# Local attention in 64-key by 32-query products, with scaling on ScalarE and the bias as a weight row

### Which function is being tuned?

```python
def shift_tokens(t):                       # second half of the channels moves by one token
    a, s = split(t, 2, -1); s = pad(s, one token)[:, :-1]; return concatenate([a, s], -1)

def local_attention(q, k, v):              # 16 heads of 64, windows of 32 queries
    # each window of 32 queries sees its own 32 keys and the 32 keys before them
    sim = einsum('bhwie,bhwje->bhwij', bq, look(bk)) * 8.0
    attn = softmax(where(mask, -max, sim), -1)
    return einsum('bhwij,bhwje->bhwie', attn, look(bv))

def attn_layer(x, Wqkv, qs, ksc, Wo):      # q, k: l2norm, scale, rotary
    ...; return local_attention(q, k, v) @ Wo

def ffn_layer(x, g, bln, W1, b1, W2, b2):
    xn = (x - mu) / sqrt(var + 1e-05) * g + bln
    a, gate = split(xn @ W1 + b1, 2, -1)
    return a * gelu(gate) @ W2 + b2

for i in range(6):
    x = attn_layer(shift_tokens(x), ...) + x
    x = ffn_layer(shift_tokens(x), ...) + x
```

### Which lines change?

Attend works on 64 keys by 32 queries: for each head and window one product, of the right pair of 32-key blocks. Windows with an odd number in their tile read V as it lies, those with an even number read a second copy VW, in which the blocks stand one further and which four DMAs fill. PW holds the placed probabilities; there are no bands with zeros. Four products that follow each other use two row halves and two column halves of the array. The result goes to the bank SP (which the similarities use too) in two halves of four blocks, each evicted by one ScalarE operation. The normalising of the feed-forward's layer norm moves from VectorE to ScalarE, with a shift of -mean times the inverse deviation that GpSimd works out; b2 is a row of W2 against a row of ones in U. YT and YC have two buffers each, and the lists of all engines are put in a new order: the last chunk of v and the projection among them.

```diff
@@ SyncE
-            def band(t, half, w, kt, v, column): ...   # 7 and 8 DMAs an item
+            def place(t, half, w, to, parity):         # 8 and 8 DMAs an item
+                sp.dma_start(PW[WIN * to:WIN * to + WIN, t, parity, :, :],
+                             PT[WIN * w:WIN * w + WIN, t, half, :, :]).then_inc(pw_in[t], 16)
+            def values(m):
...
+                sp.wait_ge(v_evac, 4 * m + 4)
+                sp.wait_ge(zeroed, 5)
+                after(sp, ot_mm, 2 * m)
+                for w in (0, 2):
+                    sp.dma_start(VW[WIN * w:WIN * w + WIN, :, :], V[WIN * w:WIN * w + WIN, m % 2, :, :]
+                                 ).then_inc(vw_in, 16)
+                sp.dma_start(VW[WIN * 3:WIN * 4, :, :], V[WIN:WIN * 2, m % 2, :, :]).then_inc(vw_in, 16)
+                sp.dma_start(VW[WIN:WIN * 2, 1, :], V[WIN * 3:WIN * 4, m % 2, 0, :]).then_inc(vw_in, 16)
@@ TensorE, step(n) after the change
+                turn_y(n)
+                turn(n - 1, 0)
+                qkv(n, 0)
+                turn(n - 1, 1)
+                qkv(n, 1)
+                turn(n - 1, 2)
+                turn(n - 1, 3)
+                shifted(n - 3)
+                qkv(n, 2)
+                sims(n - 1, 0)
+                qkv(n, 3)
+                turn(n - 1, 4)
+                turn(n - 1, 5)
+                ffn_out_mm(n - 4)
+                attend(n - 2, 0)
+                turn(n - 1, 6)
+                qkv(n, 4)
+                turn(n - 1, 7)
+                attend(n - 2, 1)
+                qkv(n, 5)
+                qkv(n - 1, 11)
+                sims(n - 1, 1)
+                turn_xn(n - 3)
+                qkv(n, 6)
+                qkv(n, 7)
+                qkv(n, 8)
+                ffn_in_mm(n - 3, 0)
+                ffn_in_mm(n - 3, 1)
+                qkv(n, 9)
+                qkv(n, 10)
+                ffn_in_mm(n - 3, 2)
+                project(n - 2)
@@ TensorE, attend
+                if r == 0:
+                    pe.wait_ge(pw_in[0], 16 * 8 * (m + 1))
+                    pe.wait_ge(pw_in[1], 16 * 8 * (m + 1))
+                    pe.wait_ge(vw_in, 16 * 4 * (m + 1))
+                    if live(m + 1):
+                        pe.wait_ge(s_shifted, 2 * m + 3)
                 else:
+                    pe.wait_ge(ot_evac, 2 * m + 1)
+                for j in range(BLK // 2):
+                    for t in range(TILES):
+                        for parity in range(2):
+                            for a in range(2):
+                                h = 2 * (BLK // 2 * r + j) + a
+                                i = a * BLK + BLK // 2 * r + j
+                                for g in range(2):
+                                    rows = slice(DH * g, DH * g + DH)
+                                    v = V[rows, m % 2, t, h * DH:(h + 1) * DH] if parity else \
+                                        VW[rows, t, h * DH:(h + 1) * DH]
+                                    c = j * P + t * DH + parity * WIN
+                                    last = mm(OB[g][DH * a:DH * a + DH, c:c + WIN], v, PW[rows, t, parity, i, :],
+                                              start=True, stop=True)
@@ ScalarE
+            def normalize_xs(q):
...
+                for t in range(TILES):
+                    last = f(XN[:, t, :], XS[:, t, :], ACT.Identity, bias=NMR[:, t:t + 1], scale=RV[:, t:t + 1])
             def evac_o(m, r):
...
+                to = OTS[:, BLK // 2 * r:BLK // 2 * (r + 1), :]
+                f(to.rearrange("p j (t g c) -> p g (j t) c", t=TILES, g=2), 
+                  SP[:, :, :, :], ACT.Copy).then_inc(ot_evac, 1)
@@ VectorE: normalize_xs and add_b2 leave; step(n) after the change
+                rope(n, 0)
+                rope(n, 1)
+                squares_sum(n, 0)
+                rope(n, 2)
+                maxima(n - 1, 0)
+                shifts(n - 1, 0)
+                stats(n - 3)
+                add_ffn(n - 4)
+                rope(n, 3)
+                squares_sum(n, 1)
+                rope(n, 4)
+                sums(n - 1, 0)
+                squares_sum(n, 2)
+                squares_sum(n, 3)
+                inverse_sums(n - 1, 0)
+                squares_sum(n, 4)
+                maxima(n - 1, 1)
+                shifts(n - 1, 1)
+                rope(n, 5)
+                sums(n - 1, 1)
+                inverse_sums(n - 1, 1)
+                squares_sum(n, 5)
+                gated(n - 3, 0)
+                gated(n - 3, 1)
+                squares_sum(n, 6)
+                squares_sum(n, 7)
+                turned(n - 1, 0)
+                gated(n - 3, 2)
+                inverse_norms(n)
+                rope(n, 6)
+                rope(n, 7)
+                turned(n - 1, 1)
+                add_heads(n - 2)
@@ GpSimd, inverse_deviation
+                ts(NMR[:, :], MV[:, :, 0], -1.0, None, ALU.mult).then_inc(nm_done, 1)
                 power(RV[:, :], MV[:, :, 1], var_eps, q, rv_done)
...
+                tt(NMR[:, :], NMR[:, :], RV[:, :], ALU.mult).then_inc(nmr_done, 1)
```

More of the change, by code:

```diff
@@ L26 @@
 FC = [(0, 128), (128, 128), (256, FF - 256)]
+ONE = FF - 256
 CH = 512
@@ L31 @@
 QK_SCALE = 8.0
-CHUNKS = [(0, 0), (0, 1), (0, 2), (0, 3), (1, 0), (0, 4), (0, 5), (1, 4), (1, 1), (1, 5), (1, 2), (1, 3)]
+CHUNKS = [(0, 0), (0, 1), (0, 2), (0, 3), (1, 0), (0, 4), (0, 5), (1, 1), (1, 4), (1, 2), (1, 3), (1, 5)]
+KBS = (0, 1, 0, 1, 0, 1, 1, 0, 1, 0, 1, 0)
 ROPES = [c for c in CHUNKS if c[1] < 4]
@@ L36 @@
 T2S = 6
-TURNS = (0, 1, 0, 1, 0, 1, 1, 0)
 SQS = 4
@@ L81, in flamingo_kernel @@
         Y = sb("Y", [P, NB * TILES, D])
-        YT = sb("YT", [P, SEQ])
+        YT = sb("YT", [P, 2, SEQ])
         SQ = sb("SQ", [P, SQS, CH])
@@ L97, in flamingo_kernel @@
         PT = sb("PT", [P, TILES, 2, HEADS, WIN])
-        BAND = [sb("BAND0", [P, NWT + 1, HEADS, WIN]), sb("BAND1", [P, NWT, HEADS, WIN])]
+        PW = sb("PW", [P, TILES, 2, HEADS, WIN])
+        VW = sb("VW", [P, TILES, INNER])
         OTS = sb("OTS", [P, BLK, SEQ])
-        YC = sb("YC", [P, TILES, D])
-        YCB = sb("YCB", [P, TILES, D])
+        YC = sb("YC", [P, 2, TILES, D])
         XS = sb("XS", [P, TILES, D])
@@ L107, in flamingo_kernel @@
         RV = sb("RV", [P, TILES])
+        NMR = sb("NMR", [P, TILES])
         G1 = sb("G1", [P, 2, SEQ])
@@ L119, in flamingo_kernel @@
         XNs = [XN, XS]
-        CTs = [YC, YCB]
+        CTs = [YC[:, 0, :, :], YC[:, 1, :, :]]
         XCT = [OTS[:, 2 * i:2 * i + 2, :].rearrange("p a n -> p (a n)") for i in range(2)]
@@ L128, in flamingo_kernel @@
         FP = [SP[:, i, :, :].rearrange("p k n -> p (k n)") for i in range(2)]
+        OB = FP
         M0 = bank("M0", [P, CH])
@@ L164, in flamingo_kernel @@
         chunk_mm = sem("chunk_mm")
+        v3_mm = sem("v3_mm")
         v_evac = sem("v_evac")
@@ L185, in flamingo_kernel @@
         p_turned = sem("p_turned")
-        band_in = [sem("band_in0"), sem("band_in1")]
+        pw_in = [sem("pw_in0"), sem("pw_in1")]
+        vw_in = sem("vw_in")
         pj_mm = sem("pj_mm")
@@ L196, in flamingo_kernel @@
         rv_done = sem("rv_done")
+        nm_done = sem("nm_done")
+        nmr_done = sem("nmr_done")
         xn_ready = sem("xn_ready")
@@ L272, in load_ffn @@
                     sp.dma_start(W2[0:fn, l % 2, c, :], w2[l, f0:f0 + fn, :]).then_inc(ffn_in, 16)
+                sp.dma_start(W2[ONE:ONE + 1, l % 2, 2, :], b2[l:l + 1, :]).then_inc(ffn_in, 16)
             for l in range(2):
@@ L281, in _, with places @@
                     sp.wait_ge(wo_in, 16)
[L282 to L288, removed]
+                    sp.wait_ge(ffn_in, 16 * 5)
+            def place(t, half, w, to, parity):
+                sp.dma_start(PW[WIN * to:WIN * to + WIN, t, parity, :, :],
+                             PT[WIN * w:WIN * w + WIN, t, half, :, :]).then_inc(pw_in[t], 16)
+            def places(m, t):
                 sp.wait_ge(p_turned, 2 * m + t + 1)
                 if t == 0:
[L291 to L294, removed]
+                    after(sp, ot_mm, 2 * m)
                 for w in range(NWT):
-                    band(t, 1, w, t, w, w)
-                for w in range(1, NWT):
-                    band(t, 0, w, t, w - 1, w)
+                    place(t, 1, w, w, w % 2)
+                    place(t, 0, w, w + 1 if w % 2 == 0 else w - 1, w % 2)
+            def values(m):
+                if not live(m):
+                    return
+                sp.wait_ge(v_evac, 4 * m + 4)
+                sp.wait_ge(zeroed, 5)
+                after(sp, ot_mm, 2 * m)
+                for w in (0, 2):
[3 more added lines that the diff above has]
+                sp.dma_start(VW[WIN:WIN * 2, 1, :], V[WIN * 3:WIN * 4, m % 2, 0, :]).then_inc(vw_in, 16)
+            values(0)
             for m in range(NBL):
-                bands(m, 0)
-                bands(m, 1)
+                places(m, 0)
+                places(m, 1)
+                values(m + 1)
                 l = m // NB + 1
@@ L306, in _ @@
```

(146 more changed lines are left out.)

51 lines of the change are left out of this document (3 added, 48 removed).

### Where does the old version spend its time?

The page is one execution under the profiler, slowest core; times in us unless marked ns, Lnnn a source line. Parts: engine busy times, 40 slices in busy tenths (PEclk is TensorE's granted clock), DMA queues, the critical chain, the costliest instruction groups (busy, mean ns, idle before and its releaser), DMA issues.

```text
span 1676.7 us, 51581 instructions
## 1 busy us (share of the span) xinstructions
PE 1562.2 (93%) x21440; PEld 1103.7 (66%) x21440; DVE 1508.7 (90%) x2396; ACT 1079.4 (64%) x1851; POOL 1121.5 (67%) x1019
## 2 busy tenths in 40 slices
PE   3579999999999999999999999999999999999985
PEld 2336677677667767676676766676677677666764
DVE  3688999999999999999999999999999999999962
ACT  2356766766676666677666666666766666676651
POOL 1277677677667767766776776677677677667750
PEclk9899999999999999999999999999999999999998
DMA  6001111112112111211211221111122111111111
GB/s 207 0 22 29 26 46 28 26 37 50 39 42 58 38 25 41 59 38 43 56 26 25 55 57 38 48 39 26 38 58 53 38 36 38 26 28 45 27 26 48
DMA packets 53348, 70.75 MB, mean 42 GB/s; under 512 B 14846, under 2 KB 25852, under 8 KB 53116
## 3 DMA queue, kind: packets, MB, share of 16 engines
q1 hardware_dynamic: 53116, 67.44, 16.2%
HBM read 19.16 MB, written 1.05 MB: 12 GB/s over the span
## 4 chain that ended last, share of the span: by engine, by line
PE 63%; DVE 20%; issue 7%; ACT 5%; POOL 1%; SPq 1%; DMA 0%; DVEq 0%; POOLq 0%
PE KB L429 25%; PE M L501 10%; PE TQ L445 8%; PE M L535 6%; DVE XN L876 4%; DVE NMX L883 4%; PE M L548 4%; PE SP L462 3%; DVE PB L892 3%; DVE YCB L921 2%; PE TQ L486 2%; PE TQ L488 2%; ACT PB L676 2%; DVE T L843 2%; DVE T L840 2%
## 5 line engine op out<-in xcount | busy, mean ns | idle before, releaser
L1007 POOL TENSOR_TENSOR T<-T 128x512 f32<-128x512 f32 x384 | 483.1, 1275 | 260.7 <-DVE T L843 260.7
L429 PE MATMUL KB<-Wqkv,YT 128*128 128x512 f32 x1152 | 572.3, 606 | 30.3 <-ACT V L684 21.0
L1018 POOL TENSOR_TENSOR T<-T,RN 128x512 f32<-128x512 f32 x384 | 388.9, 1045 | 17.9 <-DVE RN L813 17.9
L692 ACT ACTIVATE SQ<-KB 128x512 f32<-128x512 f32 x384 | 228.9, 596 | 140.0 <-PE KB L429 137.9
L840 DVE TENSOR_TENSOR T<-KB,TA 128x512 f32<-128x512 f32 x384 | 258.8, 674 | 55.7 <-ACT SQ L692 54.3
L429 PEld LDWEIGHTS KB<-Wqkv,YT 128*128 128x128 f32 x1152 | 193.9, 191 | 164.2 <-issue 76.5
L993 POOL TENSOR_TENSOR PB<-PB,RS 128x1024 f32<-128x1024 f32 x96 | 182.7, 1903 | 129.2 <-DVE RS L905 129.2
L843 DVE TENSOR_TENSOR T<-KB,TB 128x512 f32<-128x512 f32 x384 | 260.2, 678 | 0.0
L854 DVE TENSOR_REDUCE SSQ<-SQ 128x8 f32<-128x512 f32 x384 | 249.4, 669 | 7.5 <-ACT SQ L692 2.5
L445 PEld LDWEIGHTS TQ<-ident,T 128*128 128x128 f32 x1536 | 177.0, 141 | 99.5 <-issue 88.5
L445 PE MATMUL TQ<-ident,T 128*128 128x128 f32 x1536 | 222.4, 277 | 5.5 <-issue 3.5
(11 more groups left out here) (85 smaller groups left out, 2150.6 us busy)
## 6 DMA issues: line engine op xcount, KB each, us to landing
BAND<-PT SPq DMA_DIRECT2D x720, 64.0 KB, 2.0
Wqkv<-in_L_ffn_Wqkv SPq DMA_DIRECT2D x18, 512.0 KB, 4.0
Wo<-in_L_ffn_Wo SPq DMA_DIRECT2D x6, 512.0 KB, 4.5
W<-in_L_ffn_W SPq DMA_DIRECT2D x6, 341.0 KB
W<-in_L_ffn_W SPq DMA_DIRECT2D x12, 64.0 KB
out<-Y SPq DMA_DIRECT2D x1, 768.0 KB, 4.2
B<-in_L_ffn_b SPq DMA_DIRECT2D x1, 384.0 KB, 3.0
out<-Y SPq DMA_DIRECT2D x1, 256.0 KB, 3.9
```

What stands on the lines that cost most here:

```text
L429: mm(KB[(i + 1) % 2][:, :], YT[:, t * P:(t + 1) * P], Wqkv[:, layer(n) % 2, c * CH:(c + 1) * CH], start=True, stop=True).then_inc(chunk_mm, 1)
L692: f(SQ[:, i % SQS, :], KB[(k + 1) % 2][:, :], ACT.Square).then_inc(sq_done, 1)
L1007: tt(v, v, T2[:, (8 * n + i) % T2S, :], ALU.add).then_inc(added, 1)
L1018: tt(v, v, wide(r.rearrange("p (h a) -> p h a", a=1), 2, DH), ALU.mult).then_inc(qk_ready, 1)
```

### How long did it take before?

| what | value |
|---|---|
| time, median of 3 | 1678.61 us |
| profiled execution: time, span | 1678.49 us, 1676.7 us |
| granted TensorE clock, mean | 0.99 |
| busy share of the span: TensorE, VectorE | 93%, 90% |
| busy share of the span: ScalarE, GpSimd | 64%, 67% |
| the chain that ended last: TensorE, VectorE, issue, ScalarE | 63%, 20%, 7%, 5% |
| the share of 16 DMA engines | 16.2% |

### What was expected?

TensorE (busy 312 of 320 us) and VectorE (304) were taken as the bounds; with VectorE's floor at about 27 us, TensorE's round falls 1.8 us to some 30.5, 86 us over 48 rounds, giving 1,590 us, range 1,530 to 1,645.

### Did it help?

Change in run time: +2.3%.

The changed kernel takes 1717.47 us (median of 4 runs, 1715.91 to 1717.98) against 1678.3 us for the kernel before: a ratio of 1.0229, 95% interval 1.0211 to 1.0246. It is slower, and lies above the range of the prediction. The profiled execution has a span of 1715.9 us; of before it was 1676.7 us.

What follows compares the result with a forecast made beforehand.

Steps and rivals of the forecast that it cites:

- the forecast 5%: Whole kernel: predicted 1,590 us, where the kernel before takes 1678.3 us.
- the forecast gain of 1.8 us a round: Steady rounds of about 32 us: TensorE's round falls to some 30.5 us, 86 us over 48 rounds.
- VectorE falls clearly: Steady rounds: normalising (2.42 us) and bias addition (1.42 us) leave VectorE, so its floor goes to about 27 us a round.
- TensorE comes to about 29.5 us plus one of waits: some 30.5 us a round: TensorE's steady round: pieces of about 31 us, attend falling from 5.0 to 3.4 us, plus one us of waits.
- At that pace attend takes 3.0 us ... I take about 27 ns, 3.4 us: Attend on TensorE: 128 products at sims' 23 ns take 3.0 us, at 40 ns 5 us; 27 ns assumed.
- The nearest row: Sims in the earlier profile, used to price attend: 64 products as 128 records in 1.48 us, 23 ns a product.
- The count of products: Attend on TensorE: the new form needs 128 products for the old 32, taken as 3.4 us for 5.0.
- The strongest way to a slower end: Attend: products don't overlap (6.5 us), shared-bank waits add 1 us a round; about 1,720 us; chance of any slower result 0.07.
- The extra transfers have a round of slack: DMA transfers: sixteen placements and four V copies replace fifteen bands, with a round of slack.

### Why was the prediction wrong?

The main cause of the measured outcome: TensorE now sets the round, and it runs out of instructions. A DMA queue brings them in blocks of 256. The new attend is 512 TensorE instructions an item, in two groups that run in 2.0 us each, where the old one had 128 for the whole item; with the sims there are four groups of about 256 instructions in a round, and no two blocks began to arrive closer than 3.2 us. Moving the block edges alone, by 107 instructions that only wait, took the kernel from 1672.1 to 1807.9 us; at most 11.5 us of that is the waits' own time before the first round. The gaps stand on block edges, and each ends 1.2 to 1.6 us after the latest block has landed. The changed kernel's 1290 instructions a round let the edges drift through the good and the bad places: its rounds 5 to 46 take 1382.8 us. With the edges held in good places (1281 instructions a round, by leaving out waits that earlier ones cover) they take 1342.0 us. That 41 us is more than the whole loss of 39 us.

Seen by stretches, the loss against the kernel before is 19.1 us in rounds 5 to 46, 15.1 us in rounds 0 to 4 and 5.3 us in the last round and the emptying. With the edges held in good places the first became a gain of 21.7 us, the second a loss of 6.5 us and the third one of 3.6 us; what is left of the last two was not taken apart further. The clock took a small part: between rounds 5 and 46 it was granted at 1.2 GHz for 10.2 us in all, in three short stretches among the rounds with gaps, and never there in the kernel before or with the edges held in good places. Before round 5 and after round 46 it stood at 1.2 GHz for 10 and 13 us longer than in the kernel before; what that cost was not separated.

The fetch does not explain the whole miss. With the edges held the kernel takes 1672.1 us, 0.3% less than before, and not the forecast 5%. At the forecast gain of 1.8 us a round, rounds 5 to 46 would have taken 1288 us; with the edges held they take 54 us more, and the fetch adds the 41 us. The 54 us lie in the sum for TensorE's round, which was wrong without any fetch.

Point by point:

- "VectorE falls clearly": right. The normalising left VectorE (2 x 1134 ns) for ScalarE (2 x 491 ns), the bias addition vanished; put alone into the kernel before, this part gave 1653.8 us against 1677.8, a ratio of 0.9858.
- "TensorE comes to about 29.5 us plus one of waits: some 30.5 us a round": this step failed. The sum is 31 us of pieces, less 1.6 us for attend, plus 1 us of waits; even without any fetch gap a round took 31.95 us. The base was right: with VectorE relieved alone a round without gaps took 31.2 us. Of the 1.45 us that are missing, attend is 1.1, because it gave 0.5 us and not 1.6. The waits are 0.3: against VectorE's relief alone TensorE's other pieces grew by 1.3 us, in part by the wait for the two evictions of YT at the start of the round.
- "At that pace attend takes 3.0 us ... I take about 27 ns, 3.4 us": mis-sized at both ends. The old attend held TensorE for 4.5 us a round, not the 5.0 that four starts-to-ends of its groups gave, since the groups overlap their neighbours; the new one takes 4.0 us, 31 ns a product. The nearest row, sims, has 32 weight columns where attend has 64. With half the weight columns a product of attend cost 19 ns, and with twice the moving columns 31 ns as before, so at this size the weight columns set the price.
- The count of products was in the forecast (128 for 32), but only as time in the array. Their instructions were not: the fetch was put at nothing, without a reason, and cost 41 us in rounds 5 to 46. Its sign stood in the trace of before, in gaps of up to 1.6 us inside the sims put down to "issue"; there VectorE's pace of 32.4 us a round mostly hid them.
- The strongest way to a slower end, 1,720 us, has nearly the measured time, but not for its reasons; that it comes close is chance. The products do overlap (31 ns each, where one record lasts 222 ns), and attend did not wait for shifts or evictions in the rounds without gaps.
- "The extra transfers have a round of slack": right for the V copies in the steady part; without them the kernel took 1719.4 us. The placements had no run of their own; with the edges held, TensorE's weight loads waited for them 0.5 us in all over rounds 5 to 46.

The Trainium skill, page "Runtime: NRT & Kernel Launch", section "Instruction fetch mechanics", says that instructions come in blocks of 256 (16 KiB) and that crossing an edge is mostly hidden. The packets and the edges here agree with the size. The crossing was hidden here where an edge stood in the first two thirds of a dense group (records 17 to 80 of 128 in the kernel of 1672.1 us). It was not where edges stood near the end of one: gaps inside sims and attend reach 1.75 us.

### What carries over to other kernels?

Splitting a product into many small ones is also a change in instructions per microsecond: count the instructions of the densest groups (records of products and weight loads and waits) and compare them with how fast blocks of instructions begin to arrive in the trace. Gaps put down to "issue" in the middle of a group, at one remainder of the instruction's number, show that the blocks come too late. Where such gaps come and go with the rounds, take the instructions of a round by 256: the remainder says how the edges drift, and a kernel can look good or bad by where it happens to start. An engine that hides behind a slower one should be costed with its gaps, since they come out as soon as the slower one is relieved. And where the sum for a round rests on one new price, as here on that of attend's product, a range for that price belongs in the range of the time.

### What did the runs show of the hardware?

- Fetch: two blocks of TensorE's instructions never began less than 3.2 us apart in any of the eight traces (3234 to 3384 ns at the least). Every gap over 0.25 us inside a group in the steady rounds ended on a block edge, 1.2 to 1.6 us after the latest block had landed. With its edges moved by 107 instructions the same kernel took 0.3% less or 7.8% more than the kernel before.
- Separate waits on TensorE that hold at once are not free: one instruction of them took 0.11 us (209 in a row from 18.5 to 41.2 us). 102 put the first round 5.6 us later, 209 put it 17.1 us later, since TensorE waited until 24.1 us without them.
- In products of 64 rows and 64 weight columns, four places side by side, twice the moving columns (64 for 32) cost 1%.
- The same normalising operation took 337 ns on VectorE in the first stage, 1134 ns in the rounds, and 491 ns on ScalarE in the rounds.
